# Adding the attention mask on VectorE in 12 instead of 8 of 32 score banks, with a new order of the work

## The edit

The list `ADDED` of banks whose mask VectorE adds grows from 8 to 12 of 32; those banks get no matmul with the mask. The exponential of a group's fourth unit waits for GpSimd's sum over the second unit, whose buffer it overwrites, where it waited for the sum over the third. All five lists of jobs, and the order in which the `m_bank`s are used, are new; the loop starts one step earlier, as the jobs are shifted against the step. GpSimd still does all sums over keys, by a function that was moved.

```diff
-FIRST, LAST = -4, 20
+FIRST, LAST = -5, 20
...
-        ADDED = (3, 7, 11, 15, 19, 23, 27, 31,)
+        ADDED = (1, 3, 7, 9, 11, 15, 17, 19, 23, 25, 27, 31,)
...
+        def added(b, u, j):
+
+            g, t = divmod(u, NT)
+            return add_done, b * ADDS + (g * 3 + t - 1) * HG + j + 1
...
@@ weights (ScalarE)
-                if t == 0:
-                    read = b * ADDS + (g * 3 - 2) * HG + j + 1
-                elif t == 1:
-                    read = b * ADDS + (g * 3 - 1) * HG + j + 1
-                else:
-                    read = b * ADDS + (g * 3 + t - 2) * HG + j + 1
-                if read > 0:
-                    act.wait_ge(add_done, read)
+                last = b * UNITS + u - 2
+                if last >= 0:
+
+                    lb, lu = divmod(last, UNITS)
+                    act.wait_ge(*added(lb, max(lu % NT, 1) + lu // NT * NT, j))
...
@@ VectorE's list, its first lines
-                maximum(s, 1); residual(s - 2, 1); maximum(s, 2); moments1(s - 2, 1); maximum(s, 3)
-                maximum(s, 4); add_mask(s - 1, 3, 3); maximum(s, 5); graph_invert(s - 3); low_part(s, 3)
...
+                maximum(s - 1, 22); low_part(s, 0); graph_shift(s - 3); maximum(s - 1, 23); normalise(s - 2, 0)
+                maximum(s - 1, 24); add_mask(s - 2, 7, 3); elu(s - 4, 0); maximum(s - 1, 25); maximum(s - 1, 26)
+                add_mask(s - 1, 0, 1); maximum(s - 1, 27); mask_rows(s); low_part(s, 1); add_mask(s - 1, 0, 3)
...
```

More of the change, by code:

```diff
@@ L195, in taken, with sum_keys @@
             return h_done, b * NT + 2 * i + 2
+        def added(b, u, j):
+            g, t = divmod(u, NT)
+            return add_done, b * ADDS + (g * 3 + t - 1) * HG + j + 1
+        def sum_keys(eng, done, b, u, j):
+            g, t = divmod(u, NT)
+            eng.wait_ge(exp_done, b * CH + HG * u + j + 1)
+            if t == 1:
+                if j == 0 and b * G + g > 0:
+                    eng.wait_ge(den_ready, b * G + g)
+                eng.tensor_tensor(psums[:, j, :], probs[(u - 1) % 2][:, j, :], probs[u % 2][:, j, :],
+                                  ALU.add).then_inc(done, 1)
+            else:
+                eng.wait_ge(*added(b, u - 1, j))
+                eng.tensor_tensor(psums[:, j, :], psums[:, j, :], probs[u % 2][:, j, :], ALU.add).then_inc(done, 1)
         block = ctx.enter_context(nc.Block())
@@ L298, in _ @@
             for s in range(FIRST, LAST):
-                load_xT(s + 4); stack(s + 3, 1); load_rows(s + 1); load_adjT(s + 3); stack_max(s + 2, 1)
-                stack(s + 3, 2); store(s - 1); stack(s + 3, 3); load_adj(s + 4); stack_max(s + 3, 0)
-                stack(s + 4, 0)
+                load_adjT(s + 4); stack_max(s + 3, 1); stack(s + 4, 2); store(s); load_xT(s + 5)
+                stack(s + 4, 3); load_adj(s + 5); stack_max(s + 4, 0); stack(s + 5, 0); stack(s + 5, 1)
+                load_rows(s + 3)
             sp.wait_ge(d_out, 16 * B)
@@ L315, in add_keys @@
                     return
[L316 to L322, removed]
-                else:
-                    pool.wait_ge(add_done, b * ADDS + (g * 3 + t - 2) * HG + j + 1)
-                    pool.tensor_tensor(psums[:, j, :], psums[:, j, :], probs[u % 2][:, j, :],
-                                       ALU.add).then_inc(add_done, 1)
+                sum_keys(pool, add_done, b, u, j)
             def deviation1(b):
@@ L368, in _ @@
             for s in range(FIRST, LAST):
[L369 to L376, removed]
+                add_keys(s - 2, 3, 3); add_keys(s - 2, 5, 0); add_keys(s - 2, 5, 1); add_keys(s - 2, 5, 2)
+                split_xT(s); add_keys(s - 2, 5, 3); low_max(s - 1, 0); add_keys(s - 2, 6, 0)
+                add_keys(s - 2, 6, 1); add_keys(s - 2, 6, 2); add_keys(s - 2, 6, 3); add_keys(s - 2, 7, 0)
+                add_keys(s - 2, 7, 1); add_keys(s - 2, 7, 2); add_keys(s - 2, 7, 3); add_keys(s - 1, 1, 0)
+                add_keys(s - 1, 1, 1); add_keys(s - 1, 1, 2); add_keys(s - 1, 1, 3); add_keys(s - 1, 2, 0)
+                low_max(s - 1, 1); add_keys(s - 1, 2, 1); add_keys(s - 1, 2, 2); add_keys(s - 1, 2, 3)
+                deviation2(s - 4); add_keys(s - 1, 3, 0); add_keys(s - 1, 3, 1); deviation1(s - 2)
+                add_keys(s - 1, 3, 2)
         @block.scalar
@@ L520, in _ @@
             for s in range(FIRST, LAST):
[L521 to L535, removed]
+                weights(s - 2, 7, 3); graph_weights(s - 3, 2); graph_weights(s - 3, 3); weights(s - 1, 0, 0)
@@ new lines, in _ @@
+                high_part(s, 1); weights(s - 1, 0, 1); take_v(s, 0); weights(s - 1, 0, 2); weights(s - 1, 0, 3)
+                take_pT(s - 3, 0); weights(s - 1, 1, 0); weights(s - 1, 1, 1); take_pT(s - 3, 1)
+                weights(s - 1, 1, 2); weights(s - 1, 1, 3); weights(s - 1, 2, 0); take_pT(s - 3, 2)
+                high_max(s - 1, 1); high_part(s, 2); weights(s - 1, 2, 1); weights(s - 1, 2, 2)
+                weights(s - 1, 2, 3); take_pT(s - 3, 3); take_max(s - 1, 1); weights(s - 1, 3, 0)
@@ new lines, in _ @@
+                weights(s - 1, 3, 1); normalise2(s - 4); weights(s - 1, 3, 2); high_part(s, 3)
+                weights(s - 1, 3, 3); normalise1(s - 2, 0); weights(s - 1, 4, 0); weights(s - 1, 4, 1)
+                normalise1(s - 2, 1); divide(s - 3, 0); negative(s - 3, 0); weights(s - 1, 4, 2)
+                weights(s - 1, 4, 3); weights(s - 1, 5, 0); weights(s - 1, 5, 1); weights(s - 1, 5, 2)
+                take_v(s, 1); exp_negative(s - 3, 0); leaky(s - 2, 0); split_xT(s + 1); leaky(s - 2, 1)
@@ L538, in _ @@
+                leaky(s - 2, 2); weights(s - 1, 5, 3); leaky(s - 2, 3); weights(s - 1, 6, 0); high_max(s, 0)
+                weights(s - 1, 6, 1); divide(s - 3, 1); weights(s - 1, 6, 2); take_max(s, 0)
+                weights(s - 1, 6, 3); high_part(s + 1, 0); weights(s - 1, 7, 0); negative(s - 3, 1)
+                weights(s - 1, 7, 1); exp_negative(s - 3, 1); weights(s - 1, 7, 2); graph_weights(s - 2, 0)
+                graph_weights(s - 2, 1)
         @block.vector
@@ L770, in _ @@
             for s in range(FIRST, LAST):
-                maximum(s, 1); residual(s - 2, 1); maximum(s, 2); moments1(s - 2, 1); maximum(s, 3)
-                maximum(s, 4); add_mask(s - 1, 3, 3); maximum(s, 5); graph_invert(s - 3); low_part(s, 3)
-                maximum(s, 6); graph_column(s - 2, 0, 0); maximum(s, 7); graph_column(s - 2, 0, 1)
-                maximum(s, 8); graph_column(s - 2, 0, 2); mask_keys(s); graph_column(s - 2, 0, 3); maximum(s, 9)
-                graph_column(s - 2, 1, 0); add_mask(s - 1, 4, 3); graph_column(s - 2, 1, 1); maximum(s, 10)
@@ L776, in _ @@
[L776 to L780, removed]
@@ L781, in _ @@
-                maximum(s, 19); mask_rows(s + 1)
+                maximum(s - 1, 22); low_part(s, 0); graph_shift(s - 3); maximum(s - 1, 23); normalise(s - 2, 0)
+                maximum(s - 1, 24); add_mask(s - 2, 7, 3); elu(s - 4, 0); maximum(s - 1, 25); maximum(s - 1, 26)
+                add_mask(s - 1, 0, 1); maximum(s - 1, 27); mask_rows(s); low_part(s, 1); add_mask(s - 1, 0, 3)
+                elu_low(s - 4, 1); maximum(s - 1, 28); elu(s - 4, 1); turn_sums(s - 2, 1); maximum(s - 1, 29)
@@ new lines, in _ @@
+                invert(s - 2, 1); mask_graph(s); add_mask(s - 1, 1, 3); maximum(s - 1, 30); turn_back(s - 2, 1)
+                maximum(s - 1, 31); normalise(s - 2, 1); add_mask(s - 1, 2, 1); moments2(s - 4, 0)
+                if s == 0:
+                    clear_rows()
+                low_part(s, 2); add_mask(s - 1, 2, 3); maximum(s, 0); residual(s - 2, 0); maximum(s, 1)
+                moments2(s - 4, 1); maximum(s, 2); moments1(s - 2, 0); maximum(s, 3); residual(s - 2, 1)
+                maximum(s, 4); moments1(s - 2, 1); maximum(s, 5); add_mask(s - 1, 3, 3); maximum(s, 6)
@@ new lines, in _ @@
+                low_part(s, 3); maximum(s, 7); maximum(s, 8); add_mask(s - 1, 4, 1); graph_column(s - 2, 0, 0)
+                graph_invert(s - 3); graph_column(s - 2, 0, 1); mask_keys(s); graph_column(s - 2, 0, 2)
+                graph_column(s - 2, 0, 3); maximum(s, 9); graph_column(s - 2, 1, 0); add_mask(s - 1, 4, 3)
+                graph_column(s - 2, 1, 1); maximum(s, 10); graph_column(s - 2, 1, 2); graph_column(s - 2, 1, 3)
+                maximum(s, 11); turn_sums(s - 1, 0); maximum(s, 12); invert(s - 1, 0); maximum(s, 13)
@@ L782, in _ @@
+                maximum(s, 14); graph_maximum(s - 2, 0); add_mask(s - 1, 5, 3); maximum(s, 15); maximum(s, 16)
+                graph_maximum(s - 2, 1); maximum(s, 17); maximum(s, 18); add_mask(s - 1, 6, 1); maximum(s, 19)
+                graph_maximum(s - 2, 2)
                 if s == 0:
                     take_fold()
-                maximum(s, 20); turn_back(s - 1, 0); maximum(s, 21); add_mask(s - 1, 7, 3); maximum(s, 22)
-                low_part(s + 1, 1); maximum(s, 23); moments2(s - 3, 0); maximum(s, 24); add_mask(s, 0, 3)
@@ L786, in _ @@
[L786 to L792, removed]
```

(50 more changed lines are left out.)

## What the kernel has to compute

```python
def attention(x, adj):                       # all in float32
    q, k, v = x @ Wq + bq, x @ Wk + bk, x @ Wv + bv        # 8 heads of 32
    logits = jnp.einsum('bqhd,bkhd->bhqk', q, k) / np.sqrt(32)
    logits = jnp.where((adj > 0)[:, None], logits, -1e9)
    attn = jax.nn.softmax(logits, axis=-1)
    return jax.nn.relu(jnp.einsum('bhqk,bkhd->bqhd', attn, v) @ Wo + bo)

def graph_layer(x, adj):
    h = x @ W.T
    e = leaky_relu(h @ a1 + (h @ a2).T, 0.2)
    attn = jax.nn.softmax(jnp.where(adj == 0, -1e9, e), axis=2)
    return jax.nn.elu(attn @ x)

x = layernorm(x + attention(x, adj))
x = layernorm(x + graph_layer(x, adj))
```

## Baseline

| | before |
|---|---|
| time, median of 3 runs | 955.16 us (954.89 to 956.88) |
| the profiled execution: time, span | 953.26 us, 951.5 us |
| TensorE matmul busy | 886.9 us, 93% |
| VectorE busy | 842.2 us, 89% |
| GpSimd busy | 623.7 us, 66% |
| ScalarE busy | 610.2 us, 64% |
| mean granted TensorE clock | 0.982 |
| additions of the mask on VectorE | 128, mean 701 ns |
| matmuls with the mask | 384, mean 388 ns |

### Profiler output for the unedited kernel

The page is one execution under the profiler, slowest core; times in us unless marked ns, Lnnn a source line. Parts: engine busy times, 40 slices in busy tenths (PEclk is TensorE's granted clock), DMA queues, the critical chain, the costliest instruction groups (busy, mean ns, idle before and its releaser), DMA issues. The chain is left out here.

```text
span 951.5 us, 16583 instructions
## 1 busy us (share of the span) xinstructions
PE 886.9 (93%) x4716; PEld 562.2 (59%) x4716; DVE 842.2 (89%) x2183; ACT 610.2 (64%) x1201; POOL 623.7 (66%) x568
## 2 busy tenths in 40 slices
PE   3589999999999999999999999999999999999754
PEld 2445545666666666666666666666666665745343
DVE  5687998899999999999999999999999999988762
ACT  1135467575866677675767677675767777676754
POOL 1037858678676858678676867787675867767711
PEclk9699999999999999999999999999999999999997
DMA  6977766755556766755556776656566674601001
GB/s 148 180 146 136 156 112 112 156 88 135 104 136 119 156 134 113 140 117 125 115 131 132 146 144 112 132 117 120 121 137 134 123 167 71 142 13 46 14 31 45
DMA packets 68684, 111.97 MB, mean 118 GB/s; under 512 B 5617, under 2 KB 23282, under 8 KB 68594
## 3 DMA queue, kind: packets, MB, share of 16 engines
q1 hardware_dynamic: 68594, 110.91, 58.3%
HBM read 51.65 MB, written 8.39 MB: 63 GB/s over the span
## 5 line engine op out<-in xcount | busy, mean ns | idle before, releaser
L443 ACT ACTIVATE probs<-score_bank 128x512 f32<-128x512 f32 x512 | 298.0, 598 | 162.0 <-PE score_bank L876 85.7
L596 DVE CUSTOM_DVE_ANT_0 a_bank<-a_bank,mask_a 128x512 f32<-128x512 f32 x512 | 353.4, 692 | 38.7 <-PE a_bank L850 35.2
L325 POOL TENSOR_TENSOR psums<-psums,probs 128x512 f32<-128x512 f32 x256 | 341.3, 1360 | 3.5 <-ACT probs L443 3.4
L321 POOL TENSOR_TENSOR psums<-probs 128x512 f32<-128x512 f32 x128 | 188.8, 1500 | 166.2 <-PE m_bank L902 150.5
L876 PE MATMUL score_bank<-q_st,k_st 98*128 98x512 f32 x512 | 278.1, 545 | 2.1 <-ACT probs L443 2.1
L850 PE MATMUL a_bank<-k_st,q_st 96*128 96x512 f32 x512 | 225.7, 442 | 22.9 <-DVE maxes L596 12.0
L850 PEld LDWEIGHTS a_bank<-k_st,q_st 96*128 96x128 f32 x512 | 97.8, 191 | 104.7 <-DVE maxes L596 57.5
L875 PE MATMUL score_bank<-mask_t,ident_bf 128*128 128x512 bf16 x384 | 149.0, 388 | 2.9 <-ACT probs L443 2.6
L892 PE MATMUL o_bank<-probs,v 128*32 128x512 f32 x1024 | 136.9, 607 | 0.7 <-ACT probs L443 0.7
L950 PE MATMUL m_bank<-rows,g_pT 128*128 128x256 f32 x512 | 122.0, 383 | 0.8 <-ACT g_pT L493 0.8
L876 PEld LDWEIGHTS score_bank<-q_st,k_st 98*128 98x128 f32 x512 | 100.6, 196 | 31.1 <-issue 11.7
(11 more groups left out here) (98 smaller groups left out, 1385.4 us busy)
## 6 DMA issues: line engine op xcount, KB each, us to landing
adj_in<-in_adj SPq DMA_DIRECT2D x16, 1024.0 KB, 8.5
q_st<-q_h SPq DMA_DIRECT2D x64, 256.0 KB, 7.0
k_st<-k_h SPq DMA_DIRECT2D x64, 256.0 KB, 5.6
adj_in<-in_adjT SPq DMA_DIRECT2D x16, 1024.0 KB, 5.0
xT_in<-in_xT SPq DMA_DIRECT2D x16, 512.0 KB, 7.5
q_st<-q_l SPq DMA_DIRECT2D x32, 256.0 KB, 6.7
k_st<-k_l SPq DMA_DIRECT2D x32, 256.0 KB, 7.0
rows<-in_x SPq DMA_DIRECT2D x16, 512.0 KB, 3.9
```

The source lines that it names most:

```text
L321: pool.tensor_tensor(psums[:, j, :], probs[(u - 1) % 2][:, j, :], probs[u % 2][:, j, :], ALU.add).then_inc(add_done, 1)
L325: pool.tensor_tensor(psums[:, j, :], psums[:, j, :], probs[u % 2][:, j, :], ALU.add).then_inc(add_done, 1)
L443: act.activation(probs[u % 2][:, j, :], score_bank[c % 2][:], ACT.Exp, scale=SCALE).then_inc(exp_done, 1)
L596: dve.tensor_tensor_reduce(a_bank[n % 2][:], a_bank[n % 2][:], mask_a[b % 2][:, t, :], 1.0, -3.0e38, ALU.add, ALU.max, maxes[:, t, h:h + 1 ...
```

## On the chip

Run time went up by 2.8%.

The changed kernel takes 982.12 us, median of 4 executions (981.46 to 982.69), against 955.02 us (954.84 to 956.88) for the kernel before beside it: 1.0284 times as long, 95% interval 1.0252 to 1.0315. It is 27 us slower, where 961 us was forecast. The profiled execution took 981.46 us with a span of 979.7 us, 28.2 us over before.

A forecast was written before the change was run, and what follows sets the result against it. The bottleneck was to move from TensorE (54.1 us for each graph) to VectorE: 54.3 plus 0.3 us of waiting gives 54.6, 8 us more in 16 graphs, less 2 us of filling and draining: from 955 to 961 us, range 946 to 971.

The forecast's parts named there:

- Filling and draining may gain 2 us.: Time beside the 16 steady periods, about 86 us: may gain 2 us from fewer matmuls.
- The steady period: Steady stretch, time for each graph: 54.6 us, 0.5 us over the old 54.1, or 8 us in 16 graphs.
- 54.3 us of need: VectorE for each graph with four more additions: 53.5 to 54.7 us, taken as 54.3, slightly over the old period.
- gave the new order 0.3 us: Steady stretch: 0.3 us added for each graph, as two queues in order over two banks don't run without waiting.
- The price of the additions: VectorE, each graph: four additions more at 0.61 us from start to start, so 2.4 us.
- The gain on TensorE: TensorE, each graph: four mask matmuls fewer at 0.24 us, need down about 0.95 us to 53.2 us.
- The rival that the prediction named: VectorE: new order removes nearly all its waiting, period 53.5 us, end about 945 us; chance of faster 0.28.
- The looser wait: Fourth unit: lets ScalarE run ahead of GpSimd, but TensorE lost nothing there in the steady stretch; no gain counted.

## Review

### Why the prediction was wrong

The main cause of the 27 us is the new order of the jobs, not the twelve additions: with the new lists and the 8 banks of before the kernel took 984.9 us, against 982.1 us for the change and 955 us before. The largest part is lost in the first 200 us: with the first three graphs done by the lists of before, with 8 banks there, and the rest as changed, it took 969.3 us, 12.9 us less. That swap changed the lists and the banks of these graphs together; with 12 banks in them too, placed by hand in the lists of before, three of four executions took 968.7 to 974.3 us and one 982.2 us.

Point by point:

- "Filling and draining may gain 2 us." This is the step that failed. The prediction took the time beside the 16 steady periods (86 us by its count) over unchanged, with a small gain from fewer matmuls. With the periods that the traces show it is 951.5 less 16 x 53.89, or 89.3 us, before, and 979.7 less 16 x 54.57, or 106.6 us, after: 17 us longer and not 2 us shorter. VectorE turns each graph's adjacency into a mask for the keys once, and those instructions mark where the time goes: graph 3's mask came at 197.5 in place of 182.4 us, and the last graph's was 127.4 in place of 122.4 us from the end. A list made for the steady state, where every engine has jobs of several graphs at hand, runs with most jobs absent while the pipeline fills; what is left of it is nearer to a chain, where the place of a single job can count. One such place is shown: graph 0's second projection of v, put 4 to 6 row scores later, holds back ScalarE's split of graph 1's x, which may overwrite the parts of graph 0's x only when that projection has read them. Put there in the kernel before, and nothing else changed, it brought graph 3's mask 7.2 us later, and the kernel took 961.2 against 954.1 us. Moved back in the changed kernel it gave 3.4 us in the median and 4.7 us in the trace. The prediction read the lists for the steady stretch only.
- The steady period: 54.6 us was forecast, 54.6 us was measured. The forecast was 0.5 us over a period of 54.1 us counted from the groups of instructions; by the marks the period before was 53.9 us, so the change cost 0.7 us for each graph, or 10.9 us in 16 graphs where 8 us was forecast. The number came near and the reason was not right, which is luck. The prediction had VectorE at its limit by the four additions (54.3 us of need) and gave the new order 0.3 us. With the new lists and 8 banks the period was 54.9 us, with 12 banks 54.6: the additions helped, by 0.3 to 0.4 us, and the lists cost 1.0 us. VectorE's busy time after the change is 116.6 of 120 us, so 53.0 of the 54.6 us (before 113.4 of 120, or 50.9 of 53.9 us), and it still waits for row scores.
- The price of the additions: forecast 2.4 us of VectorE for each graph. Between the new lists with 8 and with 12 banks VectorE's busy time from 300 to 600 us went from 277.78 to 290.48 us, by 12.7 us in 5.5 graphs: 2.3 us. That held.
- The gain on TensorE, 0.95 us for each graph by four mask matmuls fewer, hardly reached the period: with the new lists, going from 8 to 12 banks shortened it by 0.3 to 0.4 us. Where the rest went is argued from the waits, not tried: an addition on VectorE stands between the score matmul and ScalarE's exponential, and while it is awaited ScalarE stands still. Over the whole run after the change, 137.0 us of ScalarE's idle time ahead of the exponentials was for added banks. The group of the exponentials after (busy, mean ns, idle before it):

```profile
L447 ACT ACTIVATE probs<-score_bank 128x512 f32<-128x512 f32 x512 | 301.5, 598 | 242.3 <-DVE score_bank L588 137.0
```

  Before, it was idle 162.0 us ahead of its exponentials, 85.7 of them for TensorE's scores.
- The rival that the prediction named, a better order that takes nearly all of VectorE's waiting away (a period of 53.5 us), didn't come about: with the work of before, the new order made VectorE wait 18.4 us for TensorE in 300 us where it had waited 10.7 us.
- The looser wait, by which ScalarE's exponential of a group's fourth unit waits for GpSimd's sum over the second unit and not over the third, wasn't tried by itself; it is in every kernel whose steady stretch has the new lists. From 160 to 760 us neither ScalarE nor TensorE has a wait for GpSimd's sums among its waits, before or after.

What stays open: the other 8 to 10 us of the fill, which the one job of graph 0 doesn't explain. About 6 us of them are lost while graph 1 passes: from its first row maximum to graph 2's it took 51.3 us in the changed kernel, 50.9 us with graph 0's job moved back, and 45.1 us before. Graph 1's second projection of v ends late there too (the split of graph 2's x follows its first maximum by 16.0 in place of 10.9 us), but no run moved it. Up to 3 us may be the additions in the fill: with the new lists and 8 banks graph 3's mask was 11.8 us late, with 12 banks 15.1. Nor was the clock's share split off. In the changed kernel the granted clock from 40 to 80 us was 0.83 (1.00 before), which is 1.2 GHz for 13.6 of the 40 us and at most 6.8 us of TensorE's work at 2.4 GHz; but the same late job thins out TensorE's work just ahead of the fall at 43.2 us: six of its matmuls ran from 41.25 us on in the kernel before, and none there in the changed one. With graph 0's row score matmuls issued twice the clock stayed at 0.85. The Trainium skill, page "TensorE: Matmul & The Clock Gate", section "What's actually happening", says that the throttled state is the default and that activity releases it. The traces agree in most cases: from 40 to 80 us the kernel before has 158 matmuls and a clock of 1.00, the changed one with graph 0's projection moved back 134 and 0.91, the kernel before with it put off 125 and 0.83, and the changed one 121 and 0.83. The kernel with the row scores twice doesn't fit in, with 145 matmuls and 0.85.

### What to carry to other kernels

When the order of a software pipeline changes, follow the first graph or two through the new lists by hand, with the absent jobs struck out; a steady state of equal length says nothing of the 10 or 20 us of the fill. Mark one instruction that comes once for each round and take its distances in both traces before looking at any engine's totals. And run a new schedule with the old work: only that tells what the schedule costs from what the moved work costs.

### What the runs showed of the hardware

One VectorE instruction can take six times its length beside GpSimd. `mask_a`, 128x2048 from int32 to bf16, took 1.22 us all 16 times in the changed kernel; in the kernel before it took about 1.5 us in most graphs and 2.19 us at graph 2. In the kernel with both fill and end by the lists of before, at graph 2:

```profile
95.88 8.69 POOL L409 TENSOR_TENSOR psums<-psums,probs 128x512 f32<-128x512 f32 x7
98.49 7.17 DVE L719 TENSOR_SCALAR mask_a<-adj_in 128x2048 bf16<-128x2048 int32 x1
105.57 0.69 DVE L771 CUSTOM_DVE_ANT_0 a_bank<-a_bank,mask_a 128x512 f32<-128x512 f32 x1
```

and with the same lists up to there, in the kernel with the fill alone:

```profile
94.77 7.23 POOL L407 TENSOR_TENSOR psums<-psums,probs 128x512 f32<-128x512 f32 x5
97.42 2.20 DVE L717 TENSOR_SCALAR mask_a<-adj_in 128x2048 bf16<-128x2048 int32 x1
```

In the first the mask ends 1.1 us behind the end of GpSimd's seven sums (105.66 against 104.57 us), so nearly its own length, as if it had waited for the whole unbroken row of them; in the second it was done in the middle of the row. In the first TensorE then waited 4.9 us for a maximum, and graph 2's mask came 8.9 us later than in the second, where graph 1's had been 1.1 us late. A third trace repeats it: with the fill by the lists of before and 12 banks, `mask_a` took 7.92 us and again ended 1.1 us behind a row of seven sums. The cause is argued from these two coincidences; no run took GpSimd's sums away. The Trainium skill, page "SBUF — State Buffer", section "SBUF: two separate sides", says that VectorE in a mode with two ports and GpSimd share a pair of ports by an exclusive lock that one instruction holds to its end. The traces agree in that the mask takes far longer beside GpSimd's sums; no run here shows the ports. But 7.17 less 1.22 us is 6 us, more than four of GpSimd's sums of 1.24 us, so it seems not to have been let in between them either. Why the other execution was isn't shown: in the kernel before it took only 2.19 us within an unbroken row of eight sums. The two groups of nine executions of this kernel, 4 to 9 us apart, would fit that, but only one execution has a trace. In the change itself it isn't to blame: there all 16 instructions took 1.22 us.
